# Four graph-attention layers on one core: layer 0 sums transposed, with differences as stationary values and one block in four in rounded parts

**Profile.** The page is one execution under the profiler, slowest core; times in us unless marked ns, Lnnn a source line. Parts: engine busy times, 40 slices in busy tenths (PEclk is TensorE's granted clock), DMA queues, the critical chain, the costliest instruction groups (busy, mean ns, idle before and its releaser), DMA issues.

```text
span 3345.7 us, 57759 instructions
## 1 busy us (share of the span) xinstructions
PE 3233.3 (97%) x17085; PEld 2486.9 (74%) x17085; DVE 3080.6 (92%) x6612; ACT 1506.3 (45%) x2476; POOL 1637.5 (49%) x1276
## 2 busy tenths in 40 slices
PE   8999999999999799999899999999979999999998
PEld 8999999999999688888566555565545666666665
DVE  7888888898889799999899999999989999999998
ACT  4655565565555400000354444444436444444443
POOL 0100010011001322222488888888869887888886
PEclk9999999999999899999899999999989999999999
DMA  8887788887878243444222222222212222222220
GB/s 308 322 331 307 305 336 315 313 328 309 329 301 319 105 153 140 158 147 147 95 79 94 79 82 81 93 82 91 82 70 76 94 81 80 94 92 78 94 81 32
DMA packets 87502, 560.90 MB, mean 168 GB/s; under 512 B 10384, under 2 KB 11536, under 8 KB 21776
## 3 DMA queue, kind: packets, MB, share of 16 engines
q1 hardware_dynamic: 75840, 541.10, 42.8%
q10 hardware_dynamic: 11472, 17.44, 1.4%
HBM read 474.62 MB, written 71.30 MB: 163 GB/s over the span
## 4 chain that ended last, share of the span: by engine, by line
PE 72%; DVE 12%; issue 9%; POOL 6%; ACT 1%; DVEq 0%; DMA 0%; POOLq 0%; ACTq 0%
PE ps L785 28%; PE ps L835 14%; PE ps L829 14%; DVE split L1015 6%; POOL split_lo L377 5%; PE ps L845 4%; PE ps L843 4%; PE ps L842 4%; PE ps L679 3%; DVE full L1015 2%; PE ps L811 1%; DVE Z L894 1%; ACT Xnew L580 1%; PE ps L721 0%; DVE Z L1051 0%
## 5 line engine op out<-in xcount | busy, mean ns | idle before, releaser
L377 POOL TENSOR_TENSOR split_lo<-split,split_hi 128x512 fp32r<-128x512 f32 x1024 | 1297.4, 1296 | 284.8 <-ACT split_hi L628 280.3
L835 PE MATMUL ps<-full,y_full 128*128 128x512 f32 x2048 | 1048.4, 593 | 3.0 <-DVE full L1015 3.0
L785 PE MATMUL ps<-y,pair 128*128 128x129 f32 x8192 | 969.0, 276 | 3.2 <-DVE pair L1015 3.2
L628 ACT ACTIVATE split_hi<-split 128x512 fp32r<-128x512 f32 x1024 | 620.1, 628 | 739.6 <-DVE split L1015 717.6
L785 PEld LDWEIGHTS ps<-y,pair 128*128 128x128 f32 x8192 | 945.8, 193 | 5.4 <-DVE pair L1015 3.7
L842 PE MATMUL ps<-split_hi,y_split_r 128*128 128x512 f32 x1024 | 813.4, 794 | 0.0
L1015 DVE SCALAR_TENSOR_TENSOR full<-ps,ccol,mask 128x512 f32<-128x512 f32 x1024 | 761.1, 743 | 24.6 <-PE ps L835 2.9
L1015 DVE SCALAR_TENSOR_TENSOR split<-ps,ccol,mask 128x512 f32<-128x512 f32 x1024 | 759.1, 741 | 0.0
L1015 DVE SCALAR_TENSOR_TENSOR pair<-w_rows,ccol,mask 128x512 f32<-128x512 f32 x1024 | 705.0, 749 | 6.1 <-ACT mask L470 0.8
L829 PE MATMUL ps<-bits_r,y_r 128*128 128x512 f32 x2048 | 472.4, 391 | 9.6 <-POOL y_r L385 5.8
L829 PEld LDWEIGHTS ps<-bits_r,y_r 128*128 128x128 f32 x2048 | 384.5, 189 | 91.5 <-POOL y_r L385 10.5
(11 more groups left out here) (115 smaller groups left out, 2056.5 us busy)
## 6 DMA issues: line engine op xcount, KB each, us to landing
adj_in<-in_adj_dram SPq DMA_DIRECT2D x256, 1024.0 KB, 7.3
mask<-mask_scratch SPq DMA_DIRECT2D x192, 1024.0 KB, 4.8
mask_scratch<-mask SPq DMA_DIRECT2D x64, 1024.0 KB, 4.2
X<-Xnew ACTq DMA_DIRECT2D x48, 256.0 KB, 4.1
X<-in_x_dram SPq DMA_DIRECT2D x4, 1024.0 KB, 11.8
out_dram<-Xnew ACTq DMA_DIRECT2D x16, 256.0 KB, 2.0
arows<-in_L_gnn_a_dram ACTq DMA_DIRECT2D x1, 128.0 KB, 6.3
W<-in_L_gnn_W_fc_dram ACTq DMA_DIRECT2D x1, 64.0 KB, 9.7
```

The source lines that it names most:

```text
L377: nc.gpsimd.tensor_tensor(split_lo[:, c % RING, :], split[:, c % RING, :], split_hi[:, c % RING, :].bitcast(F32), ALU.subtract).then_inc(l ...
L628: nc.scalar.activation(split_hi[:, c % RING, :], split[:, c % RING, :], ACT.Copy)\
L785: mm = pe.matmul(sums0(slot)[:, t, 0:VC], pair[:, c % RING, b, t * P:(t + 1) * P], y[:, PB * m + 2 * c + b, :], start=False, stop=end and ...
L835: pe.matmul(to, y_full[:, c, :], full[:, c % RING, :], start=opens, stop=False, skip_group_check=True).then_inc(full_free, 1)
```

**Old kernel.**

| what | value |
|---|---|
| time, median of 3 runs | 3347.12 us (3345.26 to 3347.84) |
| the profiled execution's own time | 3347.44 us |
| its span | 3345.7 us |
| mean granted TensorE clock | 0.985 |
| PE (TensorE matmul) busy | 3233.3 us, 97% |
| DVE (VectorE) busy | 3080.6 us, 92% |
| ACT (ScalarE) busy | 1506.3 us, 45% |
| POOL (GpSimd) busy | 1637.5 us, 49% |
| layer 0's sums on TensorE, first to last | 49.0 to 1116.5 us |

**Reference program.**

```python
def _L0_gnn_ref(h, adj, a):
    d = h.shape[1]
    h1 = h @ a[:d]
    h2 = h @ a[d:]
    e = leaky_relu(h1 + h2.T, negative_slope=0.01)
    attention = softmax(where(adj > 0, e, -9e15), axis=1)
    return attention @ h

x = layernorm(x + _L0_gnn_ref(x, adj, a0))   # layers 1, 2, 3 in the same frame
```

**Patch.** Layer 0 gets the form of layers 2 and 3, with one block in four (the second of every odd chunk) in rounded parts. The stationary operand is `y0` (or `y0_r` in two rounded parts), 128 columns; `full0` or `high0` and `low0` stream in 512 columns. `high0` is made by ScalarE and `low0` by GpSimd. The sums come out transposed; ScalarE copies them to `aggr` and four matmuls against `Wnat[0]` turn them into rows. `w` is read by VectorE from PSUM (banks 6 and 7) instead of from a copy in SBUF. The transposes use two PSUM banks instead of four, so a piece waits until the one two before it has been kept. The mean of x is summed by 64 matmuls in rows instead of a column. The values for parts 1 to 3 are made during the first superblock by ScalarE and VectorE.

```diff
+        def is_split0(c, b):
+            return b == 1 and c % 2 == 1
...
@@ tensor
                 for c in range(QUADS):
-                    last = pe.transpose(ps[:, 4 + t, c * P:(c + 1) * P],
+                    last = pe.transpose(ps[:, 4 + t % 2, c * P:(c + 1) * P],
                                         bytes32[:, t, c * P:(c + 1) * P], ident[:, :])
...
-                if not (isinstance(g, int) and g == 0):
-                    pe.wait_ge(piece_kept, (g - 1) * TILES + t + 1)
+                if not (isinstance(g, int) and g == 0 and t < 2):
+                    pe.wait_ge(piece_kept, g * TILES + t - 1)
...
-                for k in range(2):
-                    pe.matmul(sums0(slot)[:, 2 * k:2 * k + 2, 0:VC], zeros[:, 0:P], zeros[:, 0:2 * VC],
-                              start=True, stop=False, skip_group_check=True)
...
                     for c in range(CHUNKS):
-                        pe.wait_ge(pair_made, s * NC + CHUNKS * m + c + 1)
+                        opens, ends = m + c == 0, end and c == CHUNKS - 1
                         for b in range(2):
-                            for t in range(TILES):
-                                mm = pe.matmul(sums0(slot)[:, t, 0:VC], pair[:, c % RING, b, t * P:(t + 1) * P],
-                                               y[:, PB * m + 2 * c + b, :], start=False,
-                                               stop=end and c == CHUNKS - 1 and b == 1, skip_group_check=True)
-                        mm.then_inc(pair_free, 1)
+                            if is_split0(c, b):
+                                n = split0_of(m, c)
+                                high, low = high0[:, n % HALVES0, :], low0[:, n % HALVES0, :]
...
+                                pe.wait_ge(high0_made, split0_count(s, n + 1))
+                                for part in range(2):
+                                    pe.matmul(to, y0_r[:, n, part, :], high, start=False, stop=False,
+                                              skip_group_check=True)
+                                pe.wait_ge(low0_made, SPLITS0 + split0_count(s, n + 1))
+                                pe.matmul(to, y0_r[:, n, 0, :], low, start=False, stop=ends,
+                                          skip_group_check=True).then_inc(split0_free, 1)
+                            else:
+                                f = full0_of(m, 2 * c + b)
+                                pe.wait_ge(full0_made, full0_count(s, f + 1))
+                                pe.matmul(to, y0[:, f, :], full0[:, f % RING, :], start=opens and b == 0, stop=False,
+                                          skip_group_check=True).then_inc(full0_free, 1)
...
                         if c < TILES and (not end or not last):
                             turn_piece(s if not end else s + 1, (m + 1) % PARTS, c)
-                        if m == 2 and c == CHUNKS - 1 and not last:
-                            pe.wait_ge(piece_kept, TILES * (s * PARTS + 3) + 1)
+                        if m == 0 and c == 1 and not first:
+                            natural_sums(0, s - 1)
+                        if m == 2 and c == 5 and not last:
                             spread_w(0, s + 1)
@@ scalar
+            def high_weights0(s, m, c):
+                n = split0_of(m, c)
+                act.wait_ge(split0_made, split0_count(s, n + 1))
+                act.wait_ge(split0_free, split0_count(s, n + 1))
+                nc.scalar.activation(high0[:, n % HALVES0, :], split0[:, n % SPLITS0, :], ACT.Copy)\
+                    .then_inc(high0_made, 1)
...
             def superblock0(s, first, last):
+                if first:
+                    high_weights0(s, 0, 1)
                 for m in range(PARTS):
+                    end = m == PARTS - 1
+                    if m == 0 and not first:
+                        keep_sums(0, s - 1)
+                    for t in range(TILES):
+                        if t in (1, 3):
+                            high_weights0(s, m, t + 2)
+                        if not end or not last:
+                            keep_piece(s if not end else s + 1, (m + 1) % PARTS, t)
...
+                    for t in range(COMPARED, TILES):
+                        if t == TILES - 1:
+                            high_weights0(s, m, CHUNKS - 1)
+                        if m + 2 < PARTS or not last:
                             squash_piece(s if m + 2 < PARTS else s + 1, (m + 2) % PARTS, t)
-                    if m == 1 and not last:
-                        make_diag(0, s + 1)
-                    if m == 2 and not last:
-                        keep_w(0, s + 1)
+                    if m == 0 and not last:
+                        high_diag(0, s + 1)
+                    if not end or not last:
+                        high_weights0(s if not end else s + 1, (m + 1) % PARTS, 1)
+                    if m == 0 and not last:
+                        low_diag(0, s + 1)
                     if m == 1 and not first:
                         normalise(0, s - 1)
@@ gpsimd
+            def low_weights0(s, n):
+                pool.wait_ge(high0_made, split0_count(s, n + 1))
+                nc.gpsimd.tensor_tensor(low0[:, n % HALVES0, :], split0[:, n % SPLITS0, :],
+                                        high0[:, n % HALVES0, :].bitcast(F32), ALU.subtract).then_inc(low0_made, 1)
@@ vector (step)
+                    if l == 0 and is_split0(c, b):
+                        n = split0_of(m, c)
+                        dve.wait_ge(low0_made, split0_count(s, n + 1))
+                        to, made = split0[:, n % SPLITS0, :], split0_made
+                    elif l == 0:
+                        f = full0_of(m, k)
+                        dve.wait_ge(full0_free, full0_count(s, f + 1))
+                        to, made = full0[:, f % RING, :], full0_made
...
-                        rows = w_rows[:, slot, :] if l == 0 else ps[:, 6 + slot, :]
+                        rows = ps[:, 6 + slot, :]
```

More of the change, by code:

```diff
@@ L14 @@
 RING = 8
+SPLITS0 = 4
+HALVES0 = 2
 QB = 4
@@ L168, in gat4 @@
         pair_free = sem("pair_free")
+        full0_made = sem("full0_made")
+        full0_free = sem("full0_free")
+        split0_made = sem("split0_made")
+        high0_made = sem("high0_made")
+        low0_made = sem("low0_made")
+        split0_free = sem("split0_free")
         full_made = sem("full_made")
@@ L200, in gat4 @@
         y_high_made = sem("y_high_made")
+        lcol_made = sem("lcol_made")
+        y0_tagged = sem("y0_tagged")
         y0_made = sem("y0_made")
         y0_more = sem("y0_more")
+        y0_kept = sem("y0_kept")
+        y0_high = sem("y0_high")
+        y0_low = sem("y0_low")
+        wnat0_made = sem("wnat0_made")
         y_made = sem("y_made")
@@ L252, in gat4, with w_sums @@
         s_before = {l: sum(S for k in HAS_S if k < l) for l in range(LAYERS)}
[L254 to L263, removed]
+        def w_sums(s):
             return ps[:, bass.ds(6 + s % 2, 1), :].rearrange("p a i -> p (a i)")
@@ L268, in w_count, with full0_of, full0_count, split0_of @@
             return s_before[l] + s
+        def is_split0(c, b):
+            return b == 1 and c % 2 == 1
+        def full0_of(m, k):
+            return 3 * (m * QUADS + k // QB) + k % QB
+        def full0_count(s, f):
+            return s * 3 * PARTS * QUADS + f
+        def split0_of(m, c):
+            return m * QUADS + c // 2
+        def split0_count(s, n):
+            return s * PARTS * QUADS + n
         def split_count(l, s, c):
@@ L319, in load_part @@
             def load_part(l, s, m):
-                if l == 1 or (l == 2 and isinstance(s, int)):
-                    sp.wait_ge(pair_made, ((l * S + s - 1) * PARTS + m + 1) * CHUNKS)
+                if l == 1 and isinstance(s, int):
+                    sp.wait_ge(split0_made, split0_count(S - 1, QUADS * (m + 1)))
+                elif l == 1 or (l == 2 and isinstance(s, int)):
+                    sp.wait_ge(pair_made, (((l - 1) * S + s - 1) * PARTS + m + 1) * CHUNKS)
                 else:
@@ L390, in low_values, with low_values0, superblock0 @@
                                             y_split_r[:, b, 0, :].bitcast(F32), ALU.subtract).then_inc(y_made, 1)
+            def low_weights0(s, n):
+                pool.wait_ge(high0_made, split0_count(s, n + 1))
+                nc.gpsimd.tensor_tensor(low0[:, n % HALVES0, :], split0[:, n % SPLITS0, :],
+                                        high0[:, n % HALVES0, :].bitcast(F32), ALU.subtract).then_inc(low0_made, 1)
+            def low_values0(m):
+                pool.wait_ge(y0_high, m + 1)
+                n = slice(QUADS * m, QUADS * (m + 1))
+                nc.gpsimd.tensor_tensor(y0_r[:, n, 1, :], y0_raw[:, :, :], y0_r[:, n, 0, :].bitcast(F32),
+                                        ALU.subtract).then_inc(y0_low, 1)
+            def superblock0(s, first, last):
+                for m in range(PARTS):
+                    for j in range(QUADS):
```

(106 more changed lines are left out.)

197 lines of the change are left out of this document (111 added, 86 removed).

**Forecast.** TensorE was taken to set the pace in layer 0. Saving 3.5 us in each of 16 superblocks gives 56 us, less about 10 for waits, ending at 3300 us, 8 times in 10 between 3268 and 3338.

**Outcome.** Change in run time: -0.67%.

The changed kernel takes 3324.78 us (median of 4 runs, 3324.35 to 3326.39) against 3347.48 us for the kernel before on the same chip: a ratio of 0.9933, 95% interval 0.9916 to 0.995. It is 22.7 us faster; 47 us were forecast (3300 us, 3268 to 3338, chances 0.80 faster, 0.06 within 0.2%, 0.14 slower). The time lies inside the range, but the gain is just under half of the forecast.

What follows compares the result with a forecast made beforehand.

Steps and rivals of the forecast that it cites:

- 3.5 were forecast: Layer 0, TensorE: its work falls by 3.5 us a superblock, to some 63.2 us from 66.7.
- the forecast gave back 10: Layer 0: about 10 us lost to TensorE's waits on ScalarE's order, the first superblock's values and the last sums' turn.
- TensorE's price: Layer 0, TensorE: a full block takes 0.888 us, a rounded one 0.69; 53.7 us a superblock replace 57.3.
- The base: Layer 0 before the change: sums from 49.0 to 1116.5 us, 66.7 us a superblock, with TensorE setting the pace.
- the 56 that the forecast had: Layer 0, TensorE: 3.5 us saved in each of 16 superblocks, 56 us before anything is given back.
- Neither is over 63 us: Layer 0: VectorE a little above 58 us and ScalarE some 49 a superblock, both below TensorE's need of some 63.2.
- That one engine would set the pace: Layer 0: TensorE, needing some 63.2 us a superblock, stays the pace, with VectorE and ScalarE below it.
- my first theory after the result: Layer 0, changed kernel: VectorE, slowed by GpSimd, is the pace; dropping TensorE's third product saves at most 10 us.
- The way to the slower side: Layer 0: ScalarE's queue and two-bank transposes lose 6 us a superblock against 3.5 gained, 3387 us; slower 0.14.
- The start: Layer 0, first superblock: waits for its values, counted within the about 10 us given back.

**Why the gain was half of the prediction's.**

**The main cause.** The change did cut TensorE's work in layer 0, by 3.0 to 3.65 us a superblock where 3.5 were forecast. But TensorE then waited for others. Its waits between the first and the last normalised result of layer 0 were 43.1 us, where the forecast gave back 10: 24.4 for the low parts, 13.3 for full blocks at the six jumps of VectorE's loop, 4.6 for the high parts, 0.8 for the copies of the sums. A superblock takes 63.79 us (before: 64.84) or, every second time, when VectorE's loop jumps back, 67.98 us (before: 68.30 to 71.08). The largest single cost is VectorE's jump: with VectorE's layer 0 written out straight, without it, the changed kernel took 3294.08 us, 30.7 us less, more than the 24 us that were missing; the same edit in the kernel before changed nothing (3344.68 against 3344.26 us), since VectorE had 7 us of slack there. The second cost is GpSimd's new subtraction: cut to 8 of 512 columns, which leaves most of the low part out of the sums, it took 25.2 us off (3299.61 us), and VectorE's busy time fell from 60.74 to 57.58 us a superblock. That the subtraction stretches VectorE's operations is shown. How much of the 25.2 us this is, and how much that TensorE gets the low part sooner, is not. With both edits the kernel took 3268.88 us.

**TensorE's price: right.** The forecast priced a full block at 0.888 us and a rounded one at 0.69; the trace has 0.86 and 0.69. With the jump written out and the subtraction cut short the superblock is 61.92 us, of which TensorE is busy 61.22. Against the 64.87 us of the kernel before that is 3 us off the superblock, and 3.65 by the busy time. ScalarE came out too: 47.4 us where some 49 were forecast.

**The base: wrong.** The forecast divided layer 0's sums, 1067.5 us, by 16 and read 66.7 us as TensorE's work. TensorE's need was 64.84; the rest was its own jump after every second superblock. The kernel before with TensorE's layer 0 written out straight took 3320.27 us, 24.0 us less, with all superblocks near 64.87. TensorE's loop body shrank from two superblocks of 583 matmuls to one of 219, and the changed kernel's trace lists no such gap for it. So there was a gain that the forecast did not see, the 24 us of this jump, and it was lost as well, to VectorE's jump. The measured times fit, with some 4 us of doubt, as they come from two occasions: from 3320.27 us, the kernel before without TensorE's jump, to 3268.88 us, the changed kernel with VectorE's jump written out and the subtraction cut short, is 51.4 us, near the 56 that the forecast had for 16 superblocks of TensorE's work. That the time fell inside the forecast's range is partly luck, since two misses nearly cancel: 24.0 us gained with TensorE's jump and 30.7 lost with VectorE's.

**"Neither is over 63 us", and 10 us given back for waits: wrong.** This is the step that failed. The forecast had VectorE "a little above 58 us" and ScalarE at 49, and gave back 10 us in all, for waits on ScalarE's order, the first superblock's values and the turn of the last sums; VectorE's jump and TensorE's waits for GpSimd's low part it put at nothing. VectorE rose to 60.74 us, and beside it the jump of 5.13 us in every two superblocks had to be fitted in; per two superblocks that is 120.8 + 5.1 = 125.9 us of the 131.8 that they take. In a superblock without a jump TensorE's busy time fell from 64.84 to 61.80 us, by 3.0, and 2.0 of them were given back, as 1.7 us of waits for low parts and 0.3 for high parts. The jump took more: 30.7 us by the run without it.

**That one engine would set the pace: wrong, also in my first theory after the result.** With TensorE's third rounded product, and its wait for the low part, left out and VectorE untouched, the time was 3285.9 us, 38.9 less. With the short subtraction, which relieves VectorE by 3.2 us, the superblock without a jump fell by 1.34; with TensorE relieved by 3.0 it fell by 2.0. In the changed kernel both are busy for about 61 us of it and each stands still for the other: TensorE 2.0 us for low and high parts, which start from VectorE's products, and VectorE 2.3 us for masks, which ScalarE keeps from TensorE's transposes. For TensorE that makes 61.8 + 2.0 = 63.8 us. The lists of waits name no ring of buffers between the two here. How the waits divide between VectorE's stretched operations and the length of the way over ScalarE and GpSimd stays open.

**The way to the slower side did not come about.** The forecast's counter-case was ScalarE's queue holding the rounded parts and the transposes in two banks. TensorE's weight loads for transposes waited 1.7 us for masks in ten superblocks. For high parts, the roundings of the counter-case, they waited 19.8 us, 2 us a superblock, where it priced 6 with the transposes. For low parts they waited 33.6; that last step of the way from VectorE over ScalarE to GpSimd the counter-case did not price.

**The start.** The first sums began 10.4 us earlier (38.6 against 49.0 us), of which 6.5 were lost again up to the first normalised result. The net of 3.9 us is part of the 22.7 (19.3 is the rest of layer 0), and was not in the forecast, which put a small loss there.

**What to carry to other kernels.**

When the busiest engine of a stretch is made faster, price the next one as it will be, not as it was: what the change adds beside it (here 3 us of stretched instructions) and what its slack was hiding (here a jump of 5.13 us). Read the length of single iterations before dividing a stretch by their number; if they alternate, a loop's jump is in the average. Where two engines then need about the same, expect more than either's need (here 63.8 us with some 61 each), and read what each waits for.

**What the runs showed of the hardware.**

A loop's jump costs an engine several us in which nothing is shown but issue: 5.13 us on VectorE, 3.14 to 4.0 us on TensorE with its body of 1,166 matmuls and their weight loads. It cost the kernel nothing where the engine had slack (3344.68 us without VectorE's jump, 3344.26 with it), and is not seen on TensorE with a body of 219 matmuls. The Trainium skill's page "Runtime: NRT & Kernel Launch", section "Instruction fetch mechanics", says that a taken branch to a target outside a small window of instructions makes the sequencer fetch it by DMA before it goes on. The runs agree in that the gaps go with the jump, and the DMA view shows transfers of instructions beside it: in the changed kernel the queue q14 of kind "instruction" moves 5 packets of some 8 KB in the superblock with VectorE's jump from 475.46 to 543.44 us, one of them inside the gap of 5.13 us, and 1 in the superblock without a jump from 411.67 to 475.46 us. With VectorE's layer 0 written out straight it is 1 in each of the two superblocks from 401.86 to 528.84 us. From 150 to 1050 us the queue q8 moves 73 packets in the kernel before and 3 in the changed kernel, whose loop body on TensorE is the short one. That the fetch fills the whole gap is the page's word.

GpSimd and VectorE stretch each other, and which instructions are stretched goes with where VectorE's operands lie. Products with `w` in PSUM kept their 743 ns beside GpSimd; score products of two SBUF operands went from 289 to 491 and 580 ns on average, comparisons from 1225 to 1369. It goes the other way too: in layer 0 GpSimd's addition of 128 x 512 took 5401 ns while VectorE's products read `w` from SBUF, and 1280 ns after `w` had moved to PSUM (groups of instructions by line, in layer 0). In layer 2 of the kernel before, where `w` is in PSUM as well, it took 1334 ns. The kernel before, 300 to 1100 us:

```profile
L366 POOL TENSOR_TENSOR xsums<-xsums,Xnew 128x512 f32<-128x512 f32 x12 | 64.8, 5401 | 27.2 <-ACT Xnew L580 27.2
```

The kernel after, 300 to 1000 us:

```profile
L398 POOL TENSOR_TENSOR xsums<-xsums,Xnew 128x512 f32<-128x512 f32 x10 | 12.8, 1280 | 0.0
```

The Trainium skill's page "GPSIMD Engine Reference", section "1. Specifications", says that GpSimd's way to SBUF is shared with VectorE and that instructions of VectorE with two SBUF inputs, or in a mode that uses both ports, contend with it. The trace agrees for the products, with the numbers above; in which mode the comparisons run no trace here shows.
